# A two-layer interaction network with a small perceptron on one core: start-up work reordered, three product banks and two splits moved between engines, and folds moved to GpSimd

**Profile.** One profiled execution on the slowest core, in us unless ns is written; L12 is line 12 of the kernel. 1 busy time (PEld: TensorE's weight loads), 2 busy tenths in 40 slices (PEclk: granted clock), 3 DMA queues, 4 the chain that ended last, 5 costly groups with the idle time before them and its releaser, 6 DMA issues.

```text
span 911.8 us, 14538 instructions
## 1 busy us (share of the span) xinstructions
PE 886.2 (97%) x3955; PEld 722.4 (79%) x3955; DVE 776.5 (85%) x2399; ACT 764.2 (84%) x2460; POOL 722.2 (79%) x592
## 2 busy tenths in 40 slices
PE   7589999999999999999999999999999999999998
PEld 7468888888888788888888788888888878888874
DVE  6768888888888988889888988888888998888882
ACT  1398998888989888898988889998988888998862
POOL 6568888888888888898988889887777777777670
PEclk9899999999999999999999999999999999999999
DMA  8200000000000000000000000000000000000000
GB/s 231 74 3 4 3 4 4 3 4 3 4 3 4 3 4 3 5 3 4 3 4 4 4 3 3 4 2 1 1 1 1 1 1 1 0 1 1 2 0 1
DMA packets 11129, 9.22 MB, mean 10 GB/s; under 512 B 4326, under 2 KB 9718, under 8 KB 11047
## 3 DMA queue, kind: packets, MB, share of 16 engines
q1 hardware_dynamic: 5489, 4.98, 2.0%
q0 software_dynamic: 3520, 1.81, 1.2%
q10 hardware_dynamic: 2038, 1.50, 0.6%
HBM read 8.28 MB, written 0.00 MB: 9 GB/s over the span
## 4 chain that ended last, share of the span: by engine, by line
PE 90%; DVE 5%; issue 1%; ACT 1%; DMA 1%; ACTq 1%
PE bank L383 24%; PE bank L387 24%; PE bank L384 24%; PE bank L363 3%; PE bank L374 3%; PE bank L375 3%; PE bank L377 3%; DVE sb_acc L876 2%; DMA sb_w0t_b<-w_b 1%; PE bank L355 1%; PE bank L457 1%; DVE sb_w0m L854 1%; PE bank L369 1%; PE bank L510 1%; PE bank L448 1%
## 5 line engine op out<-in xcount | busy, mean ns | idle before, releaser
L643 ACT ACTIVATE sb_prod<-bank,sb_emb 128x128 f32<-128x128 f32 x2048 | 576.9, 376 | 88.0 <-PE bank L387 84.4
L876 DVE SCALAR_TENSOR_TENSOR sb_acc<-bank,sb_emb,sb_acc 128x128 f32<-128x128 f32 x1792 | 503.1, 343 | 48.7 <-PE bank L387 48.6
L383 PE MATMUL bank<-sb_w_hi,sb_c_hi 128*128 128x512 f32 x1024 | 403.6, 394 | 2.4 <-DVE sb_acc L876 1.7
L387 PE MATMUL bank<-sb_w_hi,sb_c_lo 128*128 128x512 f32 x1024 | 399.6, 390 | 0.0
L384 PE MATMUL bank<-sb_w_lo,sb_c_hi 128*128 128x512 f32 x1024 | 399.3, 390 | 0.0
L282 POOL TENSOR_TENSOR sb_gpair<-sb_prod 128x1024 f32<-128x1024 f32 x128 | 307.9, 2406 | 111.5 <-ACT sb_prod L643 111.5
L383 PEld LDWEIGHTS bank<-sb_w_hi,sb_c_hi 128*128 128x128 f32 x1024 | 192.5, 188 | 43.8 <-DVE sb_acc L876 3.2
L387 PEld LDWEIGHTS bank<-sb_w_hi,sb_c_lo 128*128 128x128 f32 x1024 | 192.2, 188 | 41.7 <-DVE sb_c_lo L812 0.4
L384 PEld LDWEIGHTS bank<-sb_w_lo,sb_c_hi 128*128 128x128 f32 x1024 | 192.6, 188 | 40.0
L285 POOL TENSOR_TENSOR sb_gsum<-sb_gpair 128x512 f32<-128x512 f32 x128 | 176.1, 1376 | 10.0
L273 POOL DMA_INDIRECT sb_emb<-tbl,sb_ids x110 | 106.3, 966 | 22.4 <-issue 8.5
(11 more groups left out here) (116 smaller groups left out, 453.7 us busy)
## 6 DMA issues: line engine op xcount, KB each, us to landing
sb_emb<-tbl,sb_ids POOLq DMA_INDIRECT x110, 2.4
sb_prod<-tbl SPq DMA_DIRECT2D x9, 125.0 KB
sb_wt<-W_top SPq DMA_DIRECT2D x2, 512.0 KB, 6.9
sb_prod<-tbl SPq DMA_DIRECT2D x3, 140.0 KB
sb_gpair<-tbl ACTq DMA_DIRECT2D x3, 140.0 KB
sb_gfold<-tbl ACTq DMA_DIRECT2D x2, 140.0 KB
sb_w0m<-w_a ACTq DMA_DIRECT2D x1, 256.0 KB
sb_w0m_b<-w_b ACTq DMA_DIRECT2D x1, 256.0 KB
```

The source lines that it names most:

```text
L383: nc.tensor.matmul(bank[:, :], hi, w1_hi[:, cols], start=True, stop=False)
L387: nc.tensor.matmul(bank[:, :], lo, w1_hi[:, cols], start=False, stop=True).then_inc(full, 1)
L643: last_product = nc.scalar.activation(prod[:, k % PROD_RING, cols], bank[:, cols], ACT.Copy, scale=emb[:, t, h, d0 + c:d0 + c + 1])
L876: nc.vector.scalar_tensor_tensor(out=so_far, in0=bank[:, j * MAPS:(j + 1) * MAPS], scalar=emb[:, t, h, d:d + 1], in1=before, op0=ALU.mult, ...
```

**Timings so far.**

| what | value |
|---|---|
| time, median of 3 (lowest to highest) | 915.59 us (913.98 to 916.60) |
| profiled execution: its own time, its span | 913.69 us, 911.8 us |
| TensorE busy | 886.2 us, 97% of the span |
| VectorE, ScalarE, GpSimd busy | 776.5, 764.2, 722.2 us |
| mean granted TensorE clock | 0.996 of full speed |
| chain that ended last | TensorE 90%, VectorE 5%, waits for nothing seen 1%, ScalarE 1%, DMA 1% |

**Reference program.**

```python
def _cin_forward(inputs, filters):       # inputs: 512 x 32 x 32
    x0 = inputs
    prev = inputs
    outs = []
    for W in filters:                    # 1024 x 128, then 4096 x 128
        z = jnp.einsum('bhd,bmd->bhmd', x0, prev)
        b, h, m, d = z.shape
        z = z.reshape(b, h * m, d)
        cur = jnp.einsum('bpd,pn->bnd', z, W[0])
        cur = jax.nn.relu(cur)
        prev = cur
        outs.append(cur)
    result = jnp.concatenate(outs, axis=1)
    return jnp.sum(result, axis=-1)
...
e = jnp.stack([tbl_0[ids[:, 0]], ..., tbl_31[ids[:, 31]]], axis=1)
z = _L0_rec_ref(e, L0_rec_filter_0, L0_rec_filter_1)
h = jnp.concatenate([z.reshape(z.shape[0], -1), dense_ctx], axis=1)
h = jnp.maximum(h @ W_top1 + b_top1, 0.0)
h = jnp.maximum(h @ W_top2 + b_top2, 0.0)
y = h @ W_top3
```

**Patch.**

- The selections of rows for the first tile come ahead of the first filter's work in VectorE's order, take the units as 0, 1, 2, 4, 3, 5, and ScalarE makes the flags of units 4 and 5 (two Abs and a Relu each). Every table load is cut in two, at partition 96 or 112.
- TensorE runs 20 small warm-up matmuls at the very start, 18 after the candidates of all units and 6 before `turn(0)`, in place of 14 before `turn(0)`; some of its waits come later.
- The second filter is split by other engines: ScalarE makes the high parts of pieces 0 to 5, VectorE those of 6 and 7, whose low parts GpSimd makes. VectorE splits the first group's low part in two, and makes the products of ScalarE's banks 2, 4 and 6 (`help_act`).
- The folds of tiles 0 to 2 go from VectorE to GpSimd, in groups 22, 24 and 26.

```diff
-FOLD_AT = {4: 0, 11: 1, 12: 2, 14: 3}
...
+FOLD_AT, FOLD_GROUPS = {4: 0, 11: 1}, {22: 0, 24: 1, 26: 2}
...
-WARM_UPS, WARM_AFTER = 14, 11
+WARM_AFTER = 11
...
+WARM_START, WARM_MIDDLE, WARM_ROWS = 20, 18, 6
...
-SPREAD_PARTS, MAGIC = 112, 1.5 * 2 ** 23
...
+SPREAD_PARTS, MAGIC = (96, 112), 1.5 * 2 ** 23
...
+ACT_UNITS, UNIT_ORDER = (4, 5), (0, 1, 2, 4, 3, 5)
...
-SPLIT_AT = {0: 4, 1: 5, 3: 6, 5: 7}
...
+SPLIT_AT, HIGHS_EARLY, ACT_PIECES, WT1_D_AT = {0: 4, 1: 5}, 2, 6, 7
...
+HELPED = (2, 4, 6)
...
-                cuts = (0, SPREAD_PARTS, parts) if parts > SPREAD_PARTS else (0, parts)
+                cuts = (0, max(c for c in SPREAD_PARTS if c < parts), parts)
...
-                pool.wait_ge(products, STEPS_CHUNK * (chunk + 1))
+                pool.wait_ge(products, made_by_act(STEPS_CHUNK * (chunk + 1)))
+                if chunk < BEHIND:
+                    pool.wait_ge(helped, made_by_dve(STEPS_CHUNK * (chunk + 1)))
...
+            def fold_tile(t, step):
...
+                if step == 0:
+                    pool.wait_ge(c1_free, GROUPS_TILE * (t + 1))
+                if step == 2:
+                    pool.wait_ge(final_steps, 2 * GROUPS_TILE * (t + 1))
+                if step % 2 == 0:
+                    nc.gpsimd.tensor_tensor(out=s_half[:, :], in0=s_t[:, t, 0:2 * P], in1=s_t[:, t, 2 * P:4 * P],
+                                            op=ALU.add).then_inc(mlp_fold, 1)
...
+            for i in range(ACT_PIECES, PIECES):
+                cols = slice(i * BANK, (i + 1) * BANK)
+                pool.wait_ge(w1_hi_late, i - ACT_PIECES + 1)
+                nc.gpsimd.tensor_tensor(out=w1_lo[:, cols], in0=w1_flat[:, cols], in1=w1_hi[:, cols].bitcast(f32),
+                                        op=ALU.subtract).then_inc(w1_lo_late, 1)
...
+                    if g in FOLD_GROUPS:
+                        fold_tile(FOLD_GROUPS[g], c)
...
-                if c == 0 and hq == 0:
+                if chunk == 0 and hq == 0:
+                    pe.wait_ge(lo_first, 1)
+                elif chunk == 1 and hq == 0:
+                    pe.wait_ge(lo_ready, 1)
...
+                if k - ACT_RING in HELPED:
+                    pe.wait_ge(helped, made_by_dve(k + 1 - ACT_RING))
...
-                if chunk == 0:
+                if chunk == 0 and HALF_PIECES + i < ACT_PIECES:
                     pe.wait_ge(w1_lo_ready, HALF_PIECES + i + 1)
+                elif chunk == 0:
+                    pe.wait_ge(w1_lo_late, HALF_PIECES + i + 1 - ACT_PIECES)
...
+            pe.wait_ge(pick_steps, 1)
+            for _ in range(WARM_START):
+                nc.tensor.matmul(banks[2][:, 0:P], ident_r[:, :], ident_r[:, :], start=True, stop=True)
...
-            for u in range(len(UNITS)):
+            for u in UNIT_ORDER:
...
+            pe.wait_ge(picked, 1)
+            keep_warm(WARM_MIDDLE)
             pe.wait_ge(pick_ready, 2)
             pe.wait_ge(w0_halved, 1)
...
             last.then_inc(dense_turned, 1)
-            pe.wait_ge(w0_ready, 1)
-            pe.wait_ge(w0_split, 1)
+            pe.wait_ge(most_gathered, 16 * WARM_AFTER)
+            keep_warm(WARM_ROWS)
             pe.wait_ge(dense_ready, 1)
-            pe.wait_ge(wt1_d_steps, 2)
-            pe.wait_ge(picked, 1)
-            pe.wait_ge(most_gathered, 16 * WARM_AFTER)
...
-            keep_warm(WARM_UPS)
             turn(0)
             keep_warm(3)
             for kq in range(KQ):
                 pair_sums(0, kq)
+            pe.wait_ge(w0_ready, 1)
             tail_layer1(0)
             keep_warm(2)
+            pe.wait_ge(w0_split, 1)
...
+            for n, u in enumerate(ACT_UNITS):
+                act.wait_ge(id_spread, u + 1)
+                for half in range(HALVES):
+                    at = half * UNIT * P
+                    nc.scalar.activation(unit_flags[u][:, at:at + UNIT * P], unit_banks[u][:, 0:UNIT * P], ACT.Abs,
+                                         bias=half_index_neg[:, half:half + 1]).then_inc(flag_steps, 1)
+                act.wait_ge(flag_steps, HALVES * (n + 1))
+                nc.scalar.activation(unit_flags[u], unit_flags[u], ACT.Relu, bias=1.0, scale=-1.0).then_inc(flagged_act, 1)
+            act.wait_ge(dense_in, 16 * DENSE_DMAS)
...
+                                 ACT.Copy).then_inc(dense_high, 1)
+            nc.scalar.activation(wt1_d_hi[:, :], wt1_d[:, :], ACT.Copy)
+            nc.scalar.activation(wt1_d_r[0:DENSE_LO_AT, :], wt1_d[0:DENSE_LO_AT, :], ACT.Copy).then_inc(wt1_d_high, 1)
...
             act.wait_ge(w0_steps, 4)
             nc.scalar.activation(w0q[:, :, :], w0m[:, :, :], ACT.Copy, scale=0.5).then_inc(w0_halved, 1)
...
+            act.wait_ge(dense_turned, 1)
+            nc.scalar.activation(dense_t[:, :], banks[1][0:DENSE_ROWS, 0:BATCH], ACT.Copy).then_inc(dense_ready, 1)
...
-                act.wait_ge(w1_in, 16)
+                act.wait_ge(w1_in if i < HALF_PIECES else w1_in_late, 16)
...
+                    if k not in HELPED:
+                        act.wait_ge(act_full, k + 1)
...
             tail_high_part(0)
-            for i in range(HIGHS_EARLY):
-                w1_high(i)
+            w1_high(0)
             evacuate(0)
-            for i in range(HIGHS_EARLY, HALF_PIECES):
-                w1_high(i)
+            w1_high(1)
             for kq in range(SQUARED_BY_DVE):
                 square(0, kq)
             x_high_part(1)
             tail_high_part(1)
+            for i in range(HIGHS_EARLY, ACT_PIECES):
+                w1_high(i)
             high_part(0)
...
+            for n, u in enumerate(UNIT_ORDER):
...
+                dve.wait_ge(candidates, n + 1)
...
+                nc.vector.tensor_tensor(out=rows, in0=unit_candidates(u),
...
+            dve.wait_ge(dense_high, 1)
+            nc.vector.tensor_tensor(out=dense_n[:, :, DENSE:2 * DENSE], in0=dense_sb[:, :, :],
+                                    in1=dense_n[:, :, 0:DENSE].bitcast(f32), op=ALU.subtract).then_inc(dense_staged, 1)
             dve.wait_ge(w0_in, 16 * W0_DMAS)
...
-            for u in range(len(UNITS)):
...
+            def w0_low():
+                dve.wait_ge(w0_high, 1)
+                nc.vector.tensor_tensor(out=w0q_lo[:, :, :], in0=w0q[:, :, :], in1=w0q_hi[:, :, :].bitcast(f32),
+                                        op=ALU.subtract).then_inc(w0_split, 1)
...
+            def w1_high_late(i):
+                cols = slice(i * BANK, (i + 1) * BANK)
+                dve.wait_ge(w1_in_late, 16)
+                nc.vector.tensor_copy(w1_hi[:, cols], w1_flat[:, cols]).then_inc(w1_hi_late, 1)
+            def help_act(k):
+                dve.wait_ge(act_full, k + 1)
+                bank, c = ps_act[k % ACT_RING], k // STEPS_CHUNK
+                for j in range(H_BANK):
+                    h, cols = k % STEPS_CHUNK * H_BANK + j, slice(j * MAPS, (j + 1) * MAPS)
+                    last = nc.vector.tensor_scalar(prod[:, k % PROD_RING, cols], bank[:, cols], emb[:, 0, h, c:c + 1], None, ALU.mult)
+                last.then_inc(helped, 1)
...
+                if n == 0:
+                    dve.wait_ge(hi_ready, 1)
+                    for cols, done in (slice(0, P), lo_first), (slice(P, D_GROUP * P), lo_ready):
+                        nc.vector.scalar_tensor_tensor(out=c1_lo[:, 0, cols], in0=ps_c1[:, cols], scalar=0.0,
+                                                       in1=c1_hi[:, 0, cols].bitcast(f32), op0=ALU.max,
+                                                       op1=ALU.subtract).then_inc(done, 1)
+                    return
...
+                    if g == 0 and s == 0:
+                        for i in range(ACT_PIECES, PIECES):
+                            w1_high_late(i)
                     if g == 0 and s in SPLIT_AT:
                         w1_low(SPLIT_AT[s])
+                    if g == 0 and s == WT1_D_AT:
+                        wt1_d_low()
...
             make_tail(1)
-            for i in range(HALF_PIECES):
+            w0_low()
+            for i in range(HIGHS_EARLY):
                 w1_low(i)
             for kq in FIRST_LOWS:
...
+            for i in range(HIGHS_EARLY, HALF_PIECES):
+                w1_low(i)
             low_part(0)
```

More of the change, by code:

```diff
@@ L50 @@
 FINISH_AT = {8: 0, 10: 1}
-FOLD_AT = {4: 0, 11: 1, 12: 2, 14: 3}
+FOLD_AT, FOLD_GROUPS = {4: 0, 11: 1}, {22: 0, 24: 1, 26: 2}
 Z_LO_RING = 2
 FIRST_GATHERS = 12
-WARM_UPS, WARM_AFTER = 14, 11
+WARM_AFTER = 11
+WARM_START, WARM_MIDDLE, WARM_ROWS = 20, 18, 6
 ROWS_PART, ROWS_HALF, HALVES = 10, 5, 2
 UNIT, UNITS = 3, ((0, 8), (7, 10), (10, 9), (21, 1), (24, 1), (29, 1))
-SPREAD_PARTS, MAGIC = 112, 1.5 * 2 ** 23
-ACT_UNITS = (4, 5)
+SPREAD_PARTS, MAGIC = (96, 112), 1.5 * 2 ** 23
+ACT_UNITS, UNIT_ORDER = (4, 5), (0, 1, 2, 4, 3, 5)
 PICKED = tuple(first + i * step for first, step in UNITS for i in range(UNIT))
@@ L64, with made_by_act, made_by_dve @@
 PIECES, HALF_PIECES = 8, 4
-SPLIT_AT = {0: 4, 1: 5, 3: 6, 5: 7}
-HIGHS_EARLY = 2
+SPLIT_AT, HIGHS_EARLY, ACT_PIECES, WT1_D_AT = {0: 4, 1: 5}, 2, 6, 7
```

(133 more changed lines are left out.)

**Estimate beforehand.** TensorE was taken to bound the kernel from about 60 us to the last few microseconds, with the start movable. Start 4.2 + low-part split 0.5 + ScalarE's banks 1.3 + folds 1 = 7 us, so 908.6 us, range 904.3 to 912.6.

**Effect.** New time over old: 0.9864, so faster.

| | before | after |
|---|---|---|
| time, median of 4 (lowest to highest) | 914.96 us (913.98 to 916.60) | 902.79 us (901.78 to 903.26) |
| ratio | | 0.9864, 95% interval 0.9846 to 0.9881 |
| profiled execution: its time, its span | 913.69, 911.8 us | 903.07, 901.3 us |

A forecast was written before the change was run, and what follows sets the result against it.

The forecast's parts named there:

- The folds: Tiles 0 to 2, TensorE-bound part: moving folds to GpSimd returns an estimated 1 us of 2.4 us that L383 matmuls waited.
- The warm-ups' way off the chain: Start: with the fourteen warm-ups no longer directly ahead, turn(0) begins at about 32 against 36.23 us, 4.2 us saved.
- that staging: Before turn(0): ScalarE's first x split begins near 30 us, much as before; the tile is staged near 31.8.
- The stretch from the first tail matmul to the second group: First group: 0.5 us from splitting the first low part, 1.3 us from relieving ScalarE of three banks.
- the way to the first product: From turn(0) to the first product, 9 us: ScalarE's own chain, now with four filter passes, keeps its length.
- Splitting the first low part in two: First group, on the way to the first product: takes about 0.5 us off.
- VectorE making three of ScalarE's banks: Between 45 and 60 us: three banks taken from ScalarE, two filter passes added ahead, an estimated 1.3 us less.
- the forecast's way to a loss: Start: added SyncE table transfers (3.9 us) delay last tables and second filter, GpSimd's splits hold first chunk; 918 us, slower 0.04.

**Why the prediction was right in direction and too small.**

The kernel went from 914.96 to 902.79 us. The forecast was 908.6, range 904.3 to 912.6, so faster was right and the size was not. Two things made most of the gain: the start of the first group, about 7 us, and the three groups in which VectorE had folded a tile, 5.1 us.

- **The folds were the term that failed: 1 us forecast, 5.1 us measured.** The forecast read the price of the folds from one row, 2.4 us of idle time ahead of the matmuls that open a product bank. Each of the three groups with a fold lasted 27.82 us where every other from the third on lasts 26.12. With the folds moved to GpSimd alone, all three became 26.12 us and the kernel took 909.56 instead of 915.60. The row shows a part of it only: in such a group TensorE waited 0.57 us at a product bank and 0.57 us at the next sums, whose row blames the sums' low split on VectorE, and it was busy for 26.68 instead of 26.12 us with the same number of matmuls, since the records of pipelined matmuls overlap less after a wait (at either wait two matmuls start 0.95 to 0.97 us apart and the next two 0.34, where 0.23 is the rule). 0.57 + 0.57 + 0.56 = 1.70. Comparing the lengths of two groups would have shown it at once.
- **Why a fold cost that much.** The four additions of the first fold took 0.47, 1.87, 0.54 and 2.41 us, 5.29 in all, where VectorE had 26.12 - 22.74 = 3.38 us free in a group. The two long ones work on 128 columns; each ended about 0.15 us after the GpSimd addition beside it. The sum against the free time doesn't set the price, though: the third fold's four took 1.20, 2.04, 0.55 and 2.40 us, 6.19 in all, and its group was no longer than the others. Both of TensorE's waits, until 310.54 and 312.77 us, come behind the last step alone, which VectorE ran from 307.05 to 309.46 us. The Trainium skill, "SBUF — State Buffer", section "Who interferes with whom", says that "A DVE instruction with two SBUF inputs contends with a GpSimd instruction that reads SBUF". The trace agrees: with the folds as reductions that read one SBUF tensor, in the same places on VectorE, the same steps took 0.42 us, the groups 26.12 us, and the kernel 909.16 us. With one step in each of four groups it took 910.03 us. So the folds didn't need to leave VectorE. Whether the sum of the steps or the one long step at the end of the group costs the 1.70 us was not parted.
- **The warm-ups' way off the chain was right, 4.2 us forecast at `turn(0)` and 6.0 measured.** Fourteen warm-up matmuls stood between the last split on VectorE and `turn(0)`. With nothing but the warm-ups moved, `turn(0)` came at 32.27 us instead of 36.23, and the kernel took 910.15 instead of 915.60 us. The forecast's 32 us is what this part alone gives. Some of what left the chain was the lower clock: the fourteen took 4.80 us, with 0.50 granted up to 34 us, and eighteen at 1.00 took 4.40, so fourteen at 1.00 would have taken an estimated 3.4. The whole change reached 30.21: ScalarE's x split began at 29.11 rather than 30.26, and VectorE finished its share 0.96 us later rather than 1.87, since the splits of the dense filter and of the first filter (0.69 us each) no longer stood ahead of it. The forecast had left that staging as long as before.
- **The stretch from the first tail matmul to the second group: 1.8 us forecast, 1.04 measured, and for other reasons.** The forecast let the way to the first product keep its length; it became 0.71 us shorter (6.82 to 6.11), as VectorE's copy of one bank of sums now began 0.20 us after the tail matmul instead of 0.92, with two filter splits moved behind it. Splitting the first low part in two was to take 0.5 us off; the first matmul that needs it came 0.57 us after the first product matmul instead of 0.73, 0.16 us less. In the first group 1.3 us were put on VectorE making three of ScalarE's banks. With those banks given back to ScalarE the stretch was 0.12 us longer, no more: VectorE did the bank (1.11 us) ahead of the low split that TensorE waited for. With the two in the other order the stretch was 0.92 us shorter and the kernel took 901.74 us, where the one with the banks given back took 903.11 on the same chip. The step that failed: it counted what ScalarE is relieved of and not what it puts in front of VectorE's own work.
- **Of the forecast's way to a loss one half came, and it cost less than the rest gained.** It had two parts: added table transfers push the last tables back, and GpSimd's filter splits, slower than VectorE's, hold the first chunk. The transfers did not delay the start: TensorE ended the last unit's candidates at 22.63 us, against 22.92 before. GpSimd's two filter splits did hold the two that VectorE made beside them (3.45 us instead of 1.28, until 44.32 us), and the first bank that VectorE took over from ScalarE had been full since about 41.2 us. Without that hold VectorE would have been through with the bank before ScalarE's part of the sums was ready at 44.34 us, and the low split could have begun there instead of at 45.28: an estimated 0.9 us, the same that the other order of the two gave. No run took the hold away.
- **What stays open.** The start differs from execution to execution. Four profiles of kernels that begin as before had the first tail matmul at 38.39, 39.22, 39.32 and 39.74 us, three that begin as after at 32.41, 32.67 and 33.53; by the means the change is worth 6.3 us there rather than 5.98. How much of the rest of the start is due to the order of units, the cuts of the tables or ScalarE's flags was not tried, nor was a kernel without any warm-up matmuls, so what they are worth by the clock stays open.

**What to carry to other kernels.**

Where a steady loop repeats, put a mark on one instruction per round and compare rounds: work that comes only in some rounds shows its price in their length, while idle rows spread it over several instructions and leave part of it out. An addition on VectorE of two SBUF tensors beside a GpSimd that adds most of the time costs up to the length of GpSimd's instruction (2.41 us here for one that takes 0.29); read one tensor (a reduction), move it, or put it where GpSimd's instruction is about to end. Before another engine takes over work, see what stands ahead of that work and behind it in its own queue.

**What the runs showed of the hardware.**

- A wait of VectorE for GpSimd's reads is recorded as busy time, not as idle: 2.41 us for an addition of 128 columns that takes 0.29 us at the end of the kernel, where GpSimd is idle.
- In the kernel before TensorE was idle for 5.3 us up to 29.2 us, and the granted clock was 0.50 from 28 to 34 us. The fourteen warm-up matmuls issued there took 4.80 us, and 6.15, 5.57 and 5.70 us in three more profiles of kernels with the same start; eighteen issued right behind other work, at 1.00, took 4.35 and 4.40.
- In the profile of after the granted clock was 0.50 from 892 to 894 us (0.61 and 0.69 in the microsecond on either side), in the last perceptron layers, with TensorE busy since 888.8 us. From the last mark to the end this profile took 73.0 us, where the seven other profiles took 71.5; the profiles of the two kernels that differ from after only in VectorE's help kept 1.00 there. Why the clock fell in this one execution is not shown.
